# Full attention in two passes over on-chip slots, with the masked queries of the second pass made by GpSimd

## What was changed

The full attention no longer uses KO, QO and the DRAM round trip. The weights of its projections are laid out so that each group of four heads (a pack) has 32 rows, and `strip` gathers the slots on chip: three small matmuls with a selection matrix for a pack, then a copy to KS (ScalarE) or QS (VectorE). The scores are made twice. In the first pass (`top`) queries are the rows: one matmul for a head, contracting over its 32 rows, gives 128 queries by 512 keys, and `peak` takes its row maximum on VectorE into PEAK. `lead` puts the negated maxima and the pack's queries side by side on the rows in PSUM, ScalarE copies that to LED, and GpSimd multiplies it by a mask of four columns into LIFT: four copies of Q side by side, each with the rows of one head alone. In the second pass (`raise`) one matmul for a key tile contracts over all 128 rows and gives four heads by 128 queries with the maximum subtracted already (through a row of ones in KS), and `exps` takes the exponentials. The first pass has banks 0 to 2, the second banks 3 to 5. There are 16 such units of four heads in place of 32 of two. The exponentials have the same 64 instructions of 128 by 512 as before. The windowed attention now uses KP and QP with two copies from DRAM for each tensor and part in place of one.

```diff
+PACKS = 4
+STRIP = P // PACKS
+MAXROW = SLOTS * DHEAD[FULL]
+TOP_BANKS, RAISE_BANKS = (0, 1, 2), (3, 4, 5)
+LIFTS = 3
...
+    if a == FULL:
+        strips = {what: [("strip", what, g, p) for g in range(PACKS)] for what in "kq"}
+        if p < NP - 1:
+            return [("proj_k", a, p), ("proj_q", a, p), *mids, *lows, ("proj_v", a, p), *strips["k"], *strips["q"]]
+        return [("proj_k", a, p), ("proj_q", a, p), mids[0], lows[0], mids[1], lows[1], *strips["k"], ("proj_v", a, p), *strips["q"]]
...
+def two_passes(order, lo, hi, events):
+    units = [(it, g) for it in range(NT) for g in range(PACKS)]
+    due = {}
+    total, at, slot = sum(lag(e) for e in events[1:]), 0, 0
+    for m, e in enumerate(events):
+        at += lag(e) if m else 0
+        slot = max(slot, int(4 * lo + 4 * (hi - lo) * at / max(total, 1)))
+        due.setdefault(slot, []).append(e)
+    def top(m):
+        if m < PACKS * len(units):
+            order.add("top", *units[m // PACKS], m % PACKS, bank=TOP_BANKS[m % len(TOP_BANKS)], counts=())
+    def lift(k):
+        if 0 <= k < len(units):
+            order.add("lead", *units[k])
+            order.add("lift", *units[k])
+    def raised(k, j):
+        if 0 <= k < len(units):
+            order.add("raise", *units[k], j, bank=RAISE_BANKS[(PACKS * k + j) % len(RAISE_BANKS)])
+            order.add("exps", *units[k], j)
+    def weigh(k):
+        if 0 <= k < len(units):
+            it, g = units[k]
+            order.add("weigh", FULL, 2 * it + g // 2, (g % 2,))
+    def renorm(k):
+        if 0 <= k < len(units) and units[k][1] % 2:
+            order.add("renorm", FULL, 2 * units[k][0] + units[k][1] // 2)
+    for m in range(3):
+        top(m)
+    for k in range(max(len(units) + 3, max(due) // 4 + 1)):
+        if k == len(units) + 1:
+            order.free = (MB_BANK, *TOP_BANKS)
+        lift(k - 1)
+        for j in range(PACKS):
+            if j == 3:
+                weigh(k - 2)
+            top(PACKS * k + j + 3)
+            if k < len(units):
+                order.add("peak", *units[k], j)
+            raised(k - 1, j)
+            if j == 0:
+                renorm(k - 3)
+            order.some(due.get(4 * k + j, []))
...
+        two_passes(order, PARTS[0][1] * PACKS + 4, PARTS[1][1] * PACKS + 1, light[0][:cut])
...
-        QO, KO = sb("QO", [P, H, T], BF16), sb("KO", [P, H, T], BF16)
+        QS, KS = sb("QS", [P, PACKS, T], BF16), sb("KS", [P, PACKS, T], BF16)
+        PEAK = sb("PEAK", [P, 2, P], BF16)
+        LED = sb("LED", [P, LIFTS, P], BF16)
+        LIFT = sb("LIFT", [P, LIFTS, PACKS * P], BF16)
...
-            engine.wait_ge(spread[what, p], 16 * 3 * (a + 1))
-            dst = (KP, KO, KO)[a] if what == "k" else (QP, QO, QO)[a]
+            engine.wait_ge(spread[what, p], 16 * 3 * (1 if a == POS else 2))
+            dst = KP if what == "k" else QP
...
+            def lift(ev, it, g):
+                n = ev.c["lift"]
+                pool.wait_ge(lifted, n)
+                pool.tensor_tensor(LIFT[:, n % LIFTS, :].rearrange("p (h i) -> p h i", h=PACKS),
+                                   LED[:, n % LIFTS, :].unsqueeze(1).broadcast_to([P, PACKS, P]),
+                                   w("striponly").unsqueeze(2).broadcast_to([P, PACKS, P]), ALU.mult).then_inc(stripped, 1)
...
+            def strip(ev, what, g, p):
+                take(ev)
+                pe.wait_ge(w_late, 16)
+                pe.wait_ge(low_ready, ev.last("low", FULL, p, what).c["low"])
+                src = Q3 if what == "q" else K3
+                rows = slice(STRIP * g, STRIP * g + STRIP)
+                for part in range(3):
+                    ins = pe.matmul(M(ev)[:, 0:width(p)], SEL3[what][rows, part, :], src[rows, part, cols(p)],
+                                    start=part == 0, stop=part == 2)
+                ins.then_inc(filled, 1)
+            def top(ev, it, g, j):
+                take(ev)
+                if j == 0:
+                    for part in range(NP):
+                        pe.wait_ge(*read(ev.last("strip", "k", g, part)))
+                    pe.wait_ge(*read(ev.last("strip", "q", g, part_of(it))))
+                rows = slice(STRIP * j, STRIP * j + STRIP)
+                pe.matmul(M(ev), QS[rows, g, P * it:P * it + P], KS[rows, g, :], start=True, stop=True).then_inc(topped, 1)
+            def lead(ev, it, g):
+                n = ev.c["lead"] - 1
+                pe.wait_ge(*read(ev.last("top", it, g, PACKS - 1)))
+                if n > 1:
+                    pe.wait_ge(lifted, n - 1)
+                pe.matmul(LEAD[:, n % 2, :], PEAK[:, n % 2, :], negident_b[:, :], start=True, stop=False)
+                pe.matmul(LEAD[:, n % 2, :], ident_b[:, :], QS[:, g, P * it:P * it + P], start=False, stop=True).then_inc(led, 1)
+            def raise_(ev, it, g, j):
+                take(ev)
+                n = ev.last("lead", it, g).c["lead"]
+                pe.wait_ge(stripped, n)
+                pe.matmul(M(ev), KS[:, g, P * j:P * j + P], LIFT[:, n % LIFTS, :], start=True, stop=True).then_inc(raised, 1)
...
-                pe.wait_ge(*read(ev.last("shift", a, it, hg, QUARTERS[a] - 1 if a == POS else (sets[-1] + 1) * QUARTERS[a] // 2 - 1)))
+                if a == FULL:
+                    pe.wait_ge(*read(ev.last("raise", it, 2 * hg + sets[-1], PACKS - 1)))
+                else:
+                    pe.wait_ge(*read(ev.last("shift", a, it, hg, QUARTERS[a] - 1 if a == POS else (sets[-1] + 1) * QUARTERS[a] // 2 - 1)))
...
+            def exps(ev, it, g, j):
+                e = ev.last("raise", it, g, j)
+                h0 = PACKS * (g % 2)
+                act.wait_ge(raised, e.c["raise"])
+                act.activation(probs(FULL, 2 * it + g // 2)[:, j, h0:h0 + PACKS, :], M(e).rearrange("p (h i) -> p h i", h=PACKS),
+                               ACT.Exp, scale=8.0 ** -0.5).then_inc(drained[e.bank], 1)
+            def strip(ev, what, g, p):
+                if what == "k":
+                    copy_out(ev, KS[:, g, cols(p)], M(ev)[:, 0:width(p)], ACT.Identity, bias=w("keyone"))
+            def lift(ev, it, g):
+                n = ev.c["lift"]
+                act.wait_ge(led, n)
+                act.activation(LED[:, n % LIFTS, :], LEAD[:, (n - 1) % 2, :], ACT.Copy).then_inc(lifted, 1)
...
+            def mid(ev, a, p, what):
+                dst, rest_ = (K3, Krest) if what == "k" else (Q3, Qrest)
+                dve.wait_ge(*read(ev.last(f"proj_{what}", a, p)))
+                dve.tensor_copy(dst[:, 1, cols(p)], rest_[:, cols(p)]).then_inc(mid_ready, 1)
+            def low(ev, a, p, what):
+                dst, rest_ = (K3, Krest) if what == "k" else (Q3, Qrest)
+                dve.wait_ge(mid_ready, ev.last("mid", a, p, what).c["mid"])
+                dve.tensor_tensor(dst[:, 2, cols(p)], rest_[:, cols(p)], dst[:, 1, cols(p)], ALU.subtract).then_inc(low_ready, 1)
+            def strip(ev, what, g, p):
+                if what == "q":
+                    take_in(ev)
+                    dve.tensor_copy(QS[:, g, cols(p)], M(ev)[:, 0:width(p)]).then_inc(drained[ev.bank], 1)
+            def peak(ev, it, g, j):
+                e, n = ev.last("top", it, g, j), ev.last("top", it, g, j).c["top"]
+                if n > 2 * PACKS and j == 0:
+                    dve.wait_ge(led, (n - 1) // PACKS - 1)
+                dve.wait_ge(topped, n)
+                c = STRIP * j + MAXROW
+                dve.tensor_reduce(PEAK[:, (n - 1) // PACKS % 2, c:c + 1], M(e), AX.X, ALU.max).then_inc(drained[e.bank], 1)
```

More of the change, by code:

```diff
@@ L75 @@
     ("wq2", E), ("wk2", E), ("wv2", E), ("bq2", 1), ("bk2", 1), ("bv2", E), ("wo2", E), ("bo2", E),
+    ("selq", 3 * P // 2), ("selk", 3 * P // 2), ("keyone", 1), ("striponly", 4),
 )
@@ L92 @@
 FILLS = {"turnx", "a_v", "a_q", "a_k", "a_out", "proj_q", "proj_k", "proj_v", "weigh", "renorm", "unturn", "outproj",
-         "hidden", "ffn_out", "enc", "dec", "total", "base", "down", "prep_fc", "prep_pr", "prep_u", "prep_uv"}
+         "hidden", "ffn_out", "enc", "dec", "total", "base", "down", "prep_fc", "prep_pr", "prep_u", "prep_uv", "strip"}
+PACKS = 4
[3 more added lines that the diff above has]
+LIFTS = 3
+BF16_ONE = 0x3F80
 TILES = [hi - lo for lo, hi in PARTS]
-STEPS_DVE = {"rstd": 1, "newton": 1, "a_out": 1, "renorm": 1, "bias": 1, "total": 1, "select": 1, "mid": 1}
+STEPS_DVE = {"rstd": 1, "newton": 1, "a_out": 1, "renorm": 1, "bias": 1, "total": 1, "select": 1}
 NEWTON, PICKS, RELCLIP, TERN_STEPS = 2, 5, 8, 8
@@ L168, in proj @@
     q_out = [("q_out", p)] if a == POS else []
+    mids, lows = ([(kind, a, p, what) for what in "kq"] for kind in ("mid", "low"))
+    if a == FULL:
[3 more added lines that the diff above has]
+        return [("proj_k", a, p), ("proj_q", a, p), mids[0], lows[0], mids[1], lows[1], *strips["k"], ("proj_v", a, p), *strips["q"]]
     if p == NP - 1 and a != WINDOW:
-        return [("proj_k", a, p), ks[0], ("proj_q", a, p), ("mid", a, p), ks[1], ("low", a, p), ks[2], ("proj_v", a, p),
```

(62 more changed lines are left out.)

## The computation

```python
x = x + _L1_attn_a_ref(_layernorm(x, axis=-1), ...)

def _L1_attn_a_ref(x, Wq, Wk, Wv, Wo, bo):
    N, S, E = x.shape
    H = 16
    Dh = E // 2 // H                      # 4
    scale = float(E // H) ** 0.5          # sqrt(8)
    left = x[..., :E // 2]
    q = (left @ Wq.T).reshape(N, S, H, Dh)
    k = (left @ Wk.T).reshape(N, S, H, Dh)
    v = (left @ Wv.T).reshape(N, S, H, Dh)
    energy = jnp.einsum('nqhd,nkhd->nqkh', q, k)
    att = jax.nn.softmax(energy / scale, axis=2)
    out = jnp.einsum('nqkh,nkhd->nqhd', att, v)
    return out.reshape(N, S, E // 2) @ Wo.T + bo
```

## Baseline

| | before |
|---|---|
| median of 3 runs | 409.92 us |
| profiled execution, its own time | 407.97 us |
| its span, slowest core | 405.9 us |
| PE busy, share of the span | 319.8 us, 79% |
| DVE busy | 237.8 us, 59% |
| ACT busy | 157.1 us, 39% |
| POOL busy | 37.4 us, 9% |

### Its profile

One profiled execution on the slowest core, in us unless ns is written; L12 is line 12 of the kernel. 1 busy time (PEld: TensorE's weight loads), 2 busy tenths in 40 slices (PEclk: granted clock), 3 DMA queues, 4 the chain that ended last, 5 costly groups with the idle time before them and its releaser, 6 DMA issues.

```text
span 405.9 us, 9802 instructions; the slowest of 8 cores (402.3 to 405.9 us)
## 1 busy us (share of the span) xinstructions
PE 319.8 (79%) x4102; PEld 265.0 (65%) x4102; DVE 237.8 (59%) x632; ACT 157.1 (39%) x380; POOL 37.4 (9%) x37
## 2 busy tenths in 40 slices
PE   0938788399999999897772999888786559997866
PEld 0626677389999988785561777676565356775655
DVE  4294455246544556464343888889256637986536
ACT  2513332014433334344120466656464202545660
POOL 7070000009620400000000000000000000000000
PEclk9977996779999999997896699999999588999998
DMA  7700027660503100001202000000000186000000
GB/s 165 274 1 2 1 62 163 166 157 2 107 2 87 21 2 2 2 2 27 54 0 63 18 3 2 2 2 4 2 0 2 38 155 119 2 3 2 0 2 27
DMA packets 19146, 17.66 MB, mean 44 GB/s; under 512 B 1184, under 2 KB 18080, under 8 KB 18464
## 3 DMA queue, kind: packets, MB, share of 16 engines
q1 hardware_dynamic: 19104, 17.05, 17.5%
HBM read 12.59 MB, written 4.46 MB: 42 GB/s over the span
## 4 chain that ended last, share of the span: by engine, by line
PE 58%; DVE 13%; ACT 13%; DMA 9%; issue 5%; SPq 1%; DVEq 0%; ACTq 0%
PE SB L830 9%; PE MB L932 8%; PE SB L852 7%; PE SB L801 6%; ACT PT L1070 4%; PE SB L813 4%; ACT sq L1141 3%; DMA QH<-q_scratch 3%; DVE MX L1230 2%; DMA PT<-packed_dram 2%; PE TB L842 2%; DMA QO<-slots_q 2%; PE SB L738 2%; PE SB L932 2%; PE TB L730 2%
## 5 line engine op out<-in xcount | busy, mean ns | idle before, releaser
L1070 ACT ACTIVATE PT<-SB 128x512 f32<-128x512 f32 x156 | 84.9, 595 | 109.5 <-PE SB L852 109.3
L1230 DVE TENSOR_REDUCE MX<-SB 128x128 bf16<-128x512 f32 (+3 forms) x122 | 100.1, 824 | 23.7 <-PE SB L801 12.4
L1238 DVE TENSOR_REDUCE NM<-TB 128x2 bf16<-128x256 bf16 (+2 forms) x83 | 38.7, 466 | 34.5 <-PE TB L842 34.2
L852 PE MATMUL SB<-negident_b,NM 128*128 128x256 bf16 (+1 forms) x372 | 50.7, 265 | 8.7 <-DVE NM L1238 8.7
L830 PE MATMUL SB<-QH,W 128*128 128x128 f32 x320 | 49.1, 292 | 0.0
L801 PE MATMUL SB<-QO,KO 128*128 128x128 bf16 x368 | 35.4, 232 | 17.3 <-DMA KO<-slots_k 7.7
L801 PEld LDWEIGHTS SB<-QO,KO 128*128 128x128 bf16 x368 | 23.8, 103 | 30.1 <-issue 17.3
L852 PEld LDWEIGHTS SB<-negident_b,NM 128*128 128x128 bf16 x372 | 31.5, 100 | 16.0 <-DVE NM L1238 11.2
L830 PEld LDWEIGHTS SB<-QH,W 128*128 128x128 f32 x320 | 41.6, 196 | 0.0
L730 PE MATMUL TB<-ident_b 128*128 128x128 bf16 x550 | 37.1, 229 | 4.6 <-ACT rs L1085 4.6
L730 PEld LDWEIGHTS TB<-ident_b 128*128 128x128 bf16 x550 | 35.0, 104 | 6.4 <-ACT rs L1085 5.4
(11 more groups left out here) (211 smaller groups left out, 390.5 us busy)
## 6 DMA issues: line engine op xcount, KB each, us to landing
QH<-q_scratch SPq DMA_DIRECT2D x4, 1024.0 KB, 8.5
W<-packed_dram SPq DMA_DIRECT2D x1, 1874.0 KB, 15.6
PT<-packed_dram SPq DMA_DIRECT2D x1, 968.5 KB, 8.4
W<-packed_dram SPq DMA_DIRECT2D x1, 932.0 KB, 11.0
slots_k<-K SPq DMA_DIRECT2D x4, 192.0 KB, 4.5
slots_q<-Q SPq DMA_DIRECT2D x4, 192.0 KB, 3.0
KP<-slots_k SPq DMA_DIRECT2D x4, 192.0 KB
QP<-slots_q SPq DMA_DIRECT2D x4, 192.0 KB
```

The lines of the kernel that those rows point to most:

```text
L852: ins = pe.matmul(dst, NM[:, r, i:i + 1].broadcast_to([P, P]), negident_b[:, :].unsqueeze(1).broadcast_to([P, reps, P]), start=False, stop ...
L1070: act.activation(probs(a, 2 * it + hg)[:, t, h0:h0 + nh, i0:i0 + ni], slots(a, r)[:, t, :, :], ACT.Exp, scale=8.0 ** -0.5).then_inc(draine ...
L1230: ins = dve.tensor_reduce(dst, src, AX.X, ALU.max)
L1238: dve.tensor_reduce(NM[:, r, 0:q], TB[:, 0:P * q].rearrange("p (q j) -> p q j", q=q), AX.X, ALU.max).then_inc(rowmax_ready, 1)
```

## A guess before measuring

The prediction took a ring of ScalarE, GpSimd and TensorE, 4.75 us a pack, to bound the full attention: 409.9 + 14 (ring) + 2 (late layer work) - 6 (start) = 420 us. It predicted 419 us, range 404 to 427.

## Measured

New time over old: 1.1706, so slower.

The kernel after takes 479.61 us (median of 4 runs, 479.15 to 480.32) against 409.96 us: a ratio of 1.1706, 95% interval 1.1685 to 1.1726, 70 us slower. The forecast was 419 us with a range of 404 to 427 us.

The account below looks back on a forecast made before the run.

Parts of the forecast that it names:

- VectorE stops being the limit: Full attention's steady loop: VectorE, which filled 3.89 us before, keeps only four reductions, 2.7 us a pack of four heads.
- a ring of 4.75 us a unit of four heads: Full attention: exponentials, lead copy, GpSimd product and raise follow one another, 4.35 us, plus about 0.4 us for the weighing.
- a forecast of 14 us: Full attention: the ring adds 0.86 us to each of sixteen packs, +14 us in all.
- The items of the forecast's ring: Per pack: exponentials 2.46, lead copy 0.28, GpSimd product 1.10, raise 0.4, semaphores about 0.1, weighing about 0.4 us more.
- until ScalarE can start: In the ring, TensorE raises the first bank, taking about 0.4 us before ScalarE can start its exponentials.
- Two microseconds for the layer work fed in late: Full attention: layer work fed in late adds some 2 us to ScalarE's ring.
- The gain of 6 us at the start of the stage: Start of full attention: no DRAM trip for slots and fewer slow-clock matmuls, against strips and first pass; taken as -6 us.
- The forecast's own items: Start of full attention: DRAM copies of 5.5 us saved, about 2 us of strips added; first pass had a like counterpart.
- The forecast's way to a faster kernel: Full attention: GpSimd's bf16 product takes half, weighing hides in the wait; loop about 3.8 us, kernel 403 us; faster 0.24.

## Review

### Why the prediction was wrong

The main cause of the 70 us is that TensorE ran the full attention at a granted clock of 0.50 to 0.67 (230 to 350 us), at or near its lower level of 1.2 GHz, where before it had 1.00 from 230 us on. It did so in a loop whose engines wait for each other in a ring once in each unit of four heads. With 20 idle matmuls (nobody reads their result) put into each of TensorE's waits the same kernel took 456.6 us in place of 479.6 us, with a first pass over 128 rows in place of 32 it took 451.0 us, and with the second pass one unit later 432.2 us. On the slowest core of all three the clock stood at 0.83 or more from 240 to 280 us.

- **"VectorE stops being the limit": right.** Its reductions took 0.686 us each, and it stood idle for 27.5 us waiting for the first pass.
- **ScalarE (copy of the lead), GpSimd (product) and TensorE (raise) form a ring of 4.75 us a unit of four heads, against 3.89 us before: right as a mechanism and in size, but at the full clock only.** With the renormalisation (VectorE divides the weighed values by the sums of the exponentials) put earlier in the order and a first pass over 128 rows, which leaves little but the ring, nine units in a row took 4.86 us at a clock of 1.00. That is 0.97 us over 3.89 us, 16 times 15.5 us, for a forecast of 14 us. GpSimd's product took 1.04 us, for 1.10 us taken from another product of that size. The items of the forecast's ring add up to 4.74 us.
- **The step that failed: the ring's durations were taken at the full clock.** The forecast took TensorE's matmuls and the weighing (PT times the values) at their price before, where the clock stood at 1.00 in the stage, and did not ask whether the new pattern would hold it. At 0.50 a plain unit took 7.71 us and one with a renormalisation 9.33 us; with idle matmuls, at the full clock, 5.28 and 6.70 us. The mean difference is 2.5 us, so an estimate of up to 40 us over 16 units, the largest term of all. The forecast had nothing for it.
- **What lowered the clock is not one thing.** Waits were left in place and the clock still rose when the first pass used 128 rows (0.91, with TensorE busy 12 of 20 us); the 32 rows were left in place and it rose with idle matmuls (0.85 to 1.00 from 240 to 300 us) or with the second pass one unit later, which takes the ring away (0.83). The kernel after has both, matmuls on a quarter of the rows and a wait in each unit, and any one of the three edits lifted the clock from 240 to 280 us. With 128 rows the matmuls also follow each other more closely (below), so whether the rows themselves or that spacing raised the clock stays open. The page TensorE: Matmul & The Clock Gate of the Trainium skill (Part 1) says that the clock is set by how busy the engine has been recently. The runs with idle matmuls (busy 17 to 18 of 20 us) and with the second pass later (17.75 us) agree, against 14 to 16 us in the kernel after. The run with 128 rows does not show it in its records: they have TensorE busy for less of the time (12 of 20 us) at a higher clock, and the measurement decides.
- **A second step that failed: the renormalisation's place in the order had no term.** VectorE waits for transposes that stand behind the first raise, ahead of its next reduction. This adds 1.62 us to every second unit at the low clock and 1.42 us at the full one, 11 us over the stage at the full clock; the kernel with it alone moved took 464.9 us, 15 us less.
- **A third: two shapes of matmul side by side.** At the full clock a 32-row matmul next to a 128-row one starts 0.32 us before it, and two of 128 rows 0.22 us apart. In the ring that is 5.28 - 4.86 = 0.42 us a unit, 7 us in all; with the second pass one unit later 3.67 against 2.94 us. The forecast had 0.4 us "until ScalarE can start" and no such cost.
- **Two microseconds for the layer work fed in late: too little.** Where little but the ring was left, two late units took 8.59 and 8.24 us in place of 4.86 us on the slowest core, 7 us more.
- **The gain of 6 us at the start of the stage: wrong.** The forecast's own items give 5.5 us of DRAM copies less 2 us of strips (the gathering of the slots on chip), 3.5 us; the rest rested on no row. From the cast of K to the first exponential it took 12.3 us against 12.6 us before, though no slot went through DRAM: strips, the casts of Q and a first pass at half clock (reductions and matmuls in turn, 0.6 us each) filled the time. K itself was cast later, by 7.5 us on core 1 (219.20 against 211.67 us) and by 2.6 us on core 7. On core 1 the strips of the first half of the tokens stand on the chain inside the attention before, between 189 and 197 us; that they are the reason was not tested.
- **The terms against the measured time.** At the unit prices above, ring 15.5, clock 40, renormalisation 11 and weight loads 7 us make 74 us, an estimate, against 66 us measured between the first and last exponential. Some units of the kernel after ran partly at the full clock (6.84 us), others with layer work among them took longer (up to 10.69 us), so the terms hold to some 10%. The 66 us and 6 us at the start are the 72 us between the two spans.
- **The forecast's way to a faster kernel** (GpSimd's bf16 product at half the price, 403 us) did not come: bf16 took 1.04 us. With the product made on VectorE it took 0.69 us and the kernel 487.9 us, since VectorE's wait for the lead then held back the reductions.

With all three edits (second pass one unit later, renormalisation early, first pass over 128 rows) the kernel took 415.5 us, above the 410.1 us of the kernel before on the same chip. A pair of units takes 2.94 + 4.82 = 7.76 us there, the 7.78 us of before, so the repaired loop is no dearer, and with 1.9 us still lost at the renormalisation in every second unit it is no cheaper. Its span on the slowest core is 7.5 us longer (413.4 against 405.9 us): the first exponential starts 6.6 us later (231.76 against 225.14 us), first to last takes 65.3 us in place of 62.1, with two late units of 4.21 and 7.94 us, and the part behind it is 2 us shorter. So most of what is left lies at the start of the stage.

### What to carry to other kernels

Work out a new loop twice, at both levels of TensorE's clock, above all where it has a ring of waits or matmuls on few rows; a price read at the full clock does not hold in a loop that loses it (7.71 against 5.28 us a unit here). In an order written by hand, try to put what crosses three engines one iteration ahead of its use: moving the second pass one unit later, with no operation changed, gave back 47 of the 70 us. And look at every small operation that an in-order engine has to finish ahead of its main work: the renormalisation of 0.4 us cost 1.4 to 1.6 us each time.

### What the runs showed of the hardware

- The granted clock stood at 0.50 to 0.67 (core 0, 230 to 310 us in steps of 20 us), and at 0.76 to 0.93 on the same core and stretch when 64 matmuls of 32 rows by 512 columns became ones of 128 rows, with the same count and columns. TensorE was busy 11 to 13 us of 20 in place of 14 to 15.
- Weights of a 128-row matmul loaded while another 128-row matmul streamed, 0.22 us from start to start for 512 columns; beside a 32-row matmul the load of 0.10 us came behind the stream, 0.32 us at the full clock and 0.53 us at the low one (five such steps took 296.50 - 293.84 = 2.66 us in the kernel after). The page TensorE: Matmul & The Clock Gate of the Trainium skill (Part 3, What overlaps and what doesn't) says that a weight load overlaps a running matmul only where the row groups differ. Here the overlap was seen between matmuls on the same, full set of rows, which that sentence excludes, and there the measurement decides; it was not seen between the full set and 32 rows out of it. The Trainium skill's same page (Part 3, The mechanism) speaks of row groups that do not conflict and, as a second way, of a background weight buffer; whether that acts here no run shows.
- GpSimd took 1.04 us for a bf16 product of 128 by 512 with two broadcast operands, hardly less than the 1.10 us of a float32 one; VectorE took 0.69 us for the bf16 product.
